# A three-layer perceptron: finer waits for the late tiles, and a second layer with the hidden blocks as weights

## The edit

In the late rounds VectorE computes `w_lo` one tile at a time instead of two, and each transfer's `w_hi` has a semaphore of its own. The loads of the first late round wait for just the tiles that they overwrite, not for whole groups of three, and for ScalarE to have read their inputs. In the second layer blocks of 128 rows of `h1` become the weights (128 columns) and W2 the moving operand, widened by a 33rd column that yields a constant one; the result has rows on the partitions. Four matmuls with a row of ones as weights first put b2 into PSUM. VectorE makes its half of `h1` in two pieces of 256 rows. The last layer is one VectorE operation for each block of 128 rows: ReLU, times Wout (with bout as its 33rd element), summed along the row. TensorE's sum of the low bits moves behind the second layer. The output is stored as 128x4.

```diff
--- before.py
+++ after.py
@@ -37,6 +37,7 @@
     checks = early * slots + LATE_ROUNDS * late_slots
     halves = H1 // P
     blocks = NB // P
+    HE = H2 + 1
     XW = NB + H1
 
     with ExitStack() as ctx:
@@ -61,24 +62,22 @@
         low_sum = sb("low_sum", [P, 1])
         inexact = sb("inexact", [1, 1])
         zeros = sb("zeros", [P, NB], BF16)
-        ones = sb("ones", [P, 1])
+        ones = sb("ones", [P, P])
         table_warm = sb("table_warm", [P, 1])
         held = sb("held", [P, consts.shape[1]])
         h1 = sb("h1", [P, halves, NB])
-        h2 = sb("h2", [blocks * H2, P])
-        y = sb("y", [blocks, P])
+        products = sb("products", [P, blocks, HE])
+        y = sb("y", [P, blocks])
 
         h1_ps = psum("h1_ps", [P, halves, NB])
-        h2_ps = psum("h2_ps", [blocks * H2, NB])
-        y_ps = psum("y_ps", [blocks, NB])
+        h2_ps = psum("h2_ps", [P, blocks, NB])
         inexact_ps = psum("inexact_ps", [1, 1])
 
         b1_sb = held[:, 0:halves]
-        w2_sb = held[:, halves:halves + halves * H2].rearrange("p (m h) -> p m h", m=halves)
-        at = halves + halves * H2
-        wout_sb = held[:, at:at + blocks]
-        b2_sb = held[:, at + blocks:at + blocks + 1]
-        bout_sb = held[0:blocks, at + blocks + 1:at + blocks + 2]
+        w2_sb = held[:, halves:halves + halves * HE].rearrange("p (m h) -> p m h", m=halves)
+        at = halves + halves * HE
+        wout_sb = held[:, at:at + HE]
+        b2_sb = held[0:1, at + HE:at + 2 * HE]
 
         landed = [sem(f"landed{s}") for s in range(slots)]
         late_landed = [sem(f"late_landed{s}") for s in range(late_slots)]
@@ -88,13 +87,13 @@
         ones_set = sem("ones_set")
 
         tiles_ready = sem("tiles_ready")
-        w_hi_ready = sem("w_hi_ready")
...
         x_checked = sem("x_checked")
...
         y_ready = sem("y_ready")
...
@@ -129,12 +128,16 @@
 
         @block.sync
         def _(sp):
-            def free(r, e, n, had):
-
-
-
-                end = -(-(e + n) // had) * had
-                sp.wait_ge(tiles_summed[halves - 1], r * RING + (end + LEAD + 1 - RING))
+            def free(r, e, n):
+
+
+                sp.wait_ge(tiles_summed[halves - 1], r * RING + (e + n + LEAD + 1 - RING))
+
+            def free_of_early(e, n):
+
+
+                sp.wait_ge(x_checked, early * RING - RING + -(-(e + n) // T) * T)
+                sp.wait_ge(tiles_summed[halves - 1], early * RING - RING + (e + n + LEAD))
 
             def load(r, s):
                 sp.dma_start(entries(s * T, T), xw[r * slots + (s + 1)]).then_inc(landed[s], 16)
@@ -148,20 +151,23 @@
                 load(0, s)
             with sp.Fori(1, early) as r:
                 for s in range(slots):
-                    free(r, s * T, T, T)
+                    free(r, s * T, T)
                     load(r, s)
             for k in range(LATE_ROUNDS * late_slots - 1):
                 s = k % late_slots
-                free(early + k // late_slots, s * LATE_T, LATE_T, T if k < late_slots else LATE_T)
+                if k < late_slots:
+                    free_of_early(s * LATE_T, LATE_T)
+                else:
+                    free(early + k // late_slots, s * LATE_T, LATE_T)
                 sp.dma_start(entries(s * LATE_T, LATE_T), late_xw[k]).then_inc(late_landed[s], 16)
 
-            free(rounds - 1, RING - LATE_T, LATE_T, LATE_T)
+            free(rounds - 1, RING - LATE_T, LATE_T)
             sp.dma_start(raw[:, (RING - LATE_T) * XW:RING * XW - H1],
                          late_xw[LATE_ROUNDS * late_slots - 1][:, 0:LATE_T * XW - H1]
                          ).then_inc(late_landed[late_slots - 1], 16)
             sp.dma_start(held[:], consts).then_inc(consts_landed, 16)
 
-            sp.wait_ge(y_ready, 1)
+            sp.wait_ge(y_ready, blocks)
             sp.dma_start(out, y[:]).then_inc(out_stored, 16)
 
             with sp.If(inexact_flag(sp) != 0):
...
@@ -201,20 +207,26 @@
                     last.then_inc(tiles_summed[m], 1)
 
             def sum_flag():
-                return nc.tensor.matmul(inexact_ps[:], low_sum[:], ones[:], start=True, stop=True)
+                return nc.tensor.matmul(inexact_ps[:], low_sum[:], ones[:, 0:1], start=True, stop=True)
+
+            def open_h2():
+                for j in range(blocks):
+                    last = nc.tensor.matmul(h2_ps[:, j, 0:HE], ones[0:1, :], b2_sb, start=True, stop=False,
+                                            skip_group_check=True)
+                return last
 
             def second_layer(n):
+
                 for m in range(halves):
-                    pe.wait_ge(h1_ready[m], n)
                     for j in range(blocks):
-                        last = nc.tensor.matmul(h2_ps[j * H2:(j + 1) * H2, 0:P], w2_sb[:, m, :],
-                                                h1[:, m, j * P:(j + 1) * P], start=(m == 0),
-                                                stop=(m == halves - 1), skip_group_check=True)
-                last.then_inc(h2_summed, 1)
-
-            def last_layer(n):
-                pe.wait_ge(h2_ready, n)
-                nc.tensor.matmul(y_ps[:, 0:P], wout_sb, h2[:], start=True, stop=True).then_inc(y_summed, 1)
+                        if j == 0:
+                            pe.wait_ge(h1_ready[m], 2 * n - 1 if m == halves - 1 else n)
+                        if m == halves - 1 and j == blocks // 2:
+                            pe.wait_ge(h1_ready[m], 2 * n)
+                        last = nc.tensor.matmul(h2_ps[:, j, 0:HE], h1[:, m, j * P:(j + 1) * P], w2_sb[:, m, :],
+                                                start=False, stop=(m == halves - 1), skip_group_check=True)
+                        if m == halves - 1:
+                            last.then_inc(h2_summed, 1)
 
...
@@ -223,11 +235,11 @@
             with pe.Fori(0, rounds) as r:
                 for e in range(RING):
                     multiply(r, e)
+            pe.wait_ge(consts_landed, 16)
+            open_h2()
+            second_layer(1)
             pe.wait_ge(low_summed, 1)
             sum_flag().then_inc(inexact_summed, 1)
-            pe.wait_ge(consts_landed, 16)
-            second_layer(1)
-            last_layer(1)
 
             with pe.If(inexact_flag(pe) != 0):
                 open_sums().then_inc(g_free, 1)
@@ -241,9 +253,9 @@
                                                     raw[:, t * XW:t * XW + NB],
                                                     start=False, stop=False, skip_group_check=True)
                     last.then_inc(g_free, 1)
-                sum_flag().then_inc(g_summed, 1)
+                pe.wait_ge(y_ready, blocks)
+                open_h2().then_inc(g_summed, 1)
                 second_layer(2)
-                last_layer(2)
 
         @block.vector
         def _(dve):
@@ -264,7 +276,7 @@
                 dve.wait_ge(landed[s], r * 16 + 16)
                 round_x(e).then_inc(tiles_ready, 1)
                 round_x(e + 1)
-                dve.wait_ge(w_hi_ready, r * RING + (e + T + LEAD))
+                dve.wait_ge(w_hi_ready[s], r + 1)
                 rest_of_w(e, 1).then_inc(tiles_ready, 1)
                 round_x(e + 2)
                 rest_of_w(e + 1, 2).then_inc(tiles_ready, 1)
@@ -274,10 +286,11 @@
                 dve.wait_ge(late_landed[s], r * 16 + 16 * (1 - early))
                 round_x(e).then_inc(tiles_ready, 1)
                 round_x(e + 1)
-                dve.wait_ge(w_hi_ready, r * RING + (e + LATE_T + LEAD))
-                rest_of_w(e, LATE_T).then_inc(tiles_ready, 1)
-
-            dve.wait_ge(w_hi_ready, LEAD)
+                dve.wait_ge(late_w_hi_ready[s], r + (1 - early))
+                rest_of_w(e, 1).then_inc(tiles_ready, 1)
+                rest_of_w(e + 1, 1)
+
+            dve.wait_ge(first_w_hi_ready, 1)
             nc.vector.tensor_tensor(w_lo[:, (RING - LEAD) * H1:], first_w, w_hi[:, (RING - LEAD) * H1:].bitcast(F32),
                                     ALU.subtract)
             dve.wait_ge(head_landed, 16)
@@ -291,45 +304,47 @@
             def last_half(summed, n):
                 m = halves - 1
                 dve.wait_ge(summed, n)
-                nc.vector.tensor_scalar(h1[:, m, :], h1_ps[:, m, :], b1_sb[:, m:m + 1], 0.0,
-                                        ALU.add, ALU.max).then_inc(h1_ready[m], 1)
-
-            def last_layers(n):
-                dve.wait_ge(h2_summed, n)
-                nc.vector.tensor_scalar(h2[:], h2_ps[:, 0:P], b2_sb, 0.0, ALU.add, ALU.max).then_inc(h2_ready, 1)
-                dve.wait_ge(y_summed, n)
+                for rows in (slice(0, NB // 2), slice(NB // 2, NB)):
+                    nc.vector.tensor_scalar(h1[:, m, rows], h1_ps[:, m, rows], b1_sb[:, m:m + 1], 0.0,
+                                            ALU.add, ALU.max).then_inc(h1_ready[m], 1)
+
+            def last_layer(n):
                 if n > 1:
                     dve.wait_ge(out_stored, 16 * (n - 1))
```

(43 more changed lines are left out.)

## The program it belongs to

```python
# x: (512, 12288) of zeros and ones; H1 = 256, H2 = 32
h1 = jax.nn.relu(jnp.dot(x, W1.T) + b1)
h2 = jax.nn.relu(jnp.dot(h1, W2.T) + b2)
out = jnp.dot(h2, Wout.T) + bout
```

## Where the time went without the edit

| | us |
|---|---|
| time, median of 3 runs | 102.04 (102.04 to 102.06) |
| profiled execution, its own time | 101.99 |
| its span in the trace | 100.2 |
| PE (matmul) busy | 96.1 (96% of the span) |
| PEld (weight load) busy | 69.0 (69%) |
| DVE (VectorE) busy | 70.3 (70%) |
| ACT (ScalarE) busy | 78.0 (78%) |

### Its profile

The page is one execution under the profiler, slowest core; times in us unless marked ns, Lnnn a source line. Parts: engine busy times, 40 slices in busy tenths (PEclk is TensorE's granted clock), DMA queues, the critical chain, the costliest instruction groups (busy, mean ns, idle before and its releaser), DMA issues.

```text
span 100.2 us, 1532 instructions
## 1 busy us (share of the span) xinstructions
PE 96.1 (96%) x416; PEld 69.0 (69%) x416; DVE 70.3 (70%) x163; ACT 78.0 (78%) x113; POOL 0.2 (0%) x4
## 2 busy tenths in 40 slices
PE   5999999999999999999999999999999999999971
PEld 1337766777777777777777777777778888777730
DVE  1147767887777777787777777778787678678741
ACT  5158878988888888898888888889898989989820
POOL 0000000000000000000000000000000000000000
PEclk9999999999999999999999999999999999999999
DMA  2999999999999999999999999999999999999000
GB/s 47 414 435 427 419 427 419 419 423 434 416 416 419 434 434 412 419 419 416 438 430 412 423 416 445 412 423 413 334 407 419 415 424 429 424 410 359 5 3 7
DMA packets 5483, 37.82 MB, mean 377 GB/s; under 512 B 740, under 2 KB 744, under 8 KB 2536
## 3 DMA queue, kind: packets, MB, share of 16 engines
q1 hardware_dynamic: 5480, 37.79, 91.5%
HBM read 37.79 MB, written 0.00 MB: 377 GB/s over the span
## 4 chain that ended last, share of the span: by engine, by line
PE 90%; DMA 5%; DVE 1%; ACT 1%; issue 0%; SPq 0%; ACTq 0%
PE h_ps L199 89%; DMA landing<-xw 5%; PE h_ps L210 1%; ACT h L337 1%; DVE x_r L254 0%; SPq L142 0%; PE y_ps L217 0%; DVE h L299 0%; DVE y L303 0%; ACTq L336 0%
## 5 line engine op out<-in xcount | busy, mean ns | idle before, releaser
L199 PE MATMUL h_ps<-x_r,w_lo 128*128 128x512 f32 x192 | 76.0, 396 | 0.1
L199 PE MATMUL h_ps<-x_r,w_hi 128*128 128x512 f32 x192 | 75.4, 393 | 0.0
L254 DVE CAST x_r<-landing 128x512 fp32r<-128x512 f32 x96 | 37.6, 423 | 17.6 <-DMA landing<-xw 12.7
L199 PEld LDWEIGHTS h_ps<-x_r,w_lo 128*128 128x128 f32 x192 | 36.0, 187 | 18.6 <-DVE w_lo L257 7.6
L323 ACT ACTIVATE low_copy<-landing 128x1536 bf16<-128x1536 uint16 (+1 forms) x36 | 47.7, 1325 | 0.0
L321 ACT ACTIVATE w_hi<-landing 128x768 fp32r<-128x768 f32 (+1 forms) x36 | 28.0, 777 | 15.2 <-DMA landing<-xw 13.0
L199 PEld LDWEIGHTS h_ps<-x_r,w_hi 128*128 128x128 f32 x192 | 36.1, 188 | 4.7
L257 DVE TENSOR_TENSOR w_lo<-landing,w_hi 128x512 fp32r<-128x512 f32 (+1 forms) x60 | 35.0, 583 | 4.2 <-ACT w_hi L321 4.2
L323 ACT ACTIVATION_READ_ACCUMULATOR low_copy<-landing x36 | 6.7, 187 | 0.0
L190 PE MATMUL h_ps<-zeros 128*128 128x512 bf16 x10 | 4.5, 634 | 0.0
L190 PEld LDWEIGHTS h_ps<-zeros 128*128 128x128 bf16 x10 | 1.5, 151 | 2.8 <-issue 2.8
(11 more groups left out here) (13 smaller groups left out, 2.0 us busy)
## 6 DMA issues: line engine op xcount, KB each, us to landing
landing<-xw SPq DMA_DIRECT2D x23, 1152.0 KB, 5.5
landing<-late_xw SPq DMA_DIRECT2D x11, 768.0 KB, 5.9
landing<-xw SPq DMA_DIRECT2D x1, 896.0 KB, 4.9
landing<-late_xw SPq DMA_DIRECT2D x1, 640.0 KB, 6.4
landing<-xw SPq DMA_DIRECT2D x1, 384.0 KB, 3.2
held<-consts SPq DMA_DIRECT2D x1, 36.0 KB, 6.2
out<-y SPq DMA_DIRECT2D x1, 2.0 KB
```

Source lines behind the costliest of these rows:

```text
L199: last = nc.tensor.matmul(h1_ps[:, m, :], w[:, at + m * P:at + (m + 1) * P], x, start=False, stop=False, skip_group_check=True)
L254: return nc.vector.tensor_copy(x_of(x_r, e), raw_x(e))
```

## Measured

Change in run time: +2.0%.

| | before | after |
|---|---|---|
| time, median us | 102.04 | 104.17 |
| profiled execution, its own time, us | 101.99 | 104.38 |
| its span, us | 100.2 | 102.6 |
| DVE busy, us | 70.3 | 70.9 |
| PEld busy, us | 69.0 | 73.3 |

The changed kernel is slower: ratio 1.020, 95% interval 1.018 to 1.022, so 2.1 us.

A forecast was written before the change was run, and what follows sets the result against it. TensorE was taken to bound the first layer and then, through weight loads, the tail. Tail +0.4 us and first layer -0.1, with 0 to 0.2 for the store, were rounded down to +0.25: 102.3 us, range 101.5 to 102.75.

The forecast's parts named there:

- the store: At the kernel's end: storing 128 short rows in place of four costs 0 to 0.2 us more.
- The tail's weight loads: After the first layer: 24 records at roughly 0.11 us, 2.6 us of TensorE, set the tail, which ends 0.4 us later.
- VectorE's last operations: Last layer: four operations of 0.25 us each, from 98.0 us, end at 99.05, against 98.61 before.
- The first layer: First-layer matmuls: earlier late loads and finer w_lo remove only small hesitations between matmuls, a gain of 0.1 us.

## Looking back

### Why the prediction was wrong

- **Main cause: the store.** The prediction allowed 0 to 0.2 us for storing 128 short rows in place of four long ones. That step failed. The changed store alone, put on the old kernel, cost 1.77 us (103.82 against 102.05), and the changed kernel with the old form of store took 102.29 us in place of 104.17. In the traces the store took 2.84 us from its issue to the end of SyncE's wait, in place of 1.21. That is most of the 2.1 us by which the kernel got slower, and puts the time above the predicted range of 101.5 to 102.75.
- **Why the store is late.** Short pieces alone do not do it: four of 16 bytes took 1.17 us from issue to the end of the wait. Nor does a large number of them: sixteen of 128 bytes took 2.85 us. Every late store went out over 16 DMA engines in place of 4, its wait ends with the last engine, and two things made engines late. On the old kernel the core loaded 16 KB of instructions just as the store's packets started: in all four stores over 16 engines there, one engine's packets started only as that load ended, within 0.02 us, and landed 1.6 to 2.0 us after the first engine's. That the load ran on the same engine is inferred from these times. And with 128 pieces of 16 bytes side by side in the output the other engines straggled as well, over 1.3 us, against 0.17 us with the same pieces 512 bytes apart. In the changed kernel's trace the instructions came 0.7 us after the store's last packet, so there the straggling is the cause of the delay. This rests on one trace; no run wrote the pieces apart on the changed kernel.
- The Trainium skill, page "DMA: Bandwidth & Descriptors", section "Why a DMA increments its semaphore by 16 and not by 1", says that each of the up to 16 engines that a transfer uses posts its own increment once its data has landed, and that their number is the largest up to 16 that divides the slowest dimension of both sides. The traces agree: 4 landings of data for 4 rows, 16 for 16 and for 128, and SyncE passed its wait 0.02 us after the last of them.
- **The tail's weight loads: mechanism right, size short.** It was predicted that loads of 128 columns at about 0.11 us a record would make TensorE set the tail and cost 0.4 us. Measured: 24 records in 2.98 us (96.11 to 99.09), 0.124 us each, and 0.65 us more from the start of the last first-layer matmul to the store's issue (3.56 against 2.91). Leaving out b2's eight records shortened that stretch to 3.08 us and the time from 102.29 to 101.93 us, so they lay on the path.
- The Trainium skill, page "TensorE: Matmul & The Clock Gate", section "LDWEIGHTS (loading the stationary operand)", puts a load at its columns divided by 1.2, in ns, whatever the rows, so 107 ns for 128 columns. The trace agrees on the rows: b2's matmuls, with weights of a single row, took 0.125 us a record (1.00 us for 8), W2's, with 128 rows, 0.119 (1.90 for 16). These records, each with its 33 moving columns, lie somewhat over the 107 ns.
- **VectorE's last operations: over-sized.** Four operations of 0.25 us in a row were predicted behind the first block, from 98.0 to 99.05 (by their sum 99.0). They took 0.19 us, and the accumulator's read of 0.08 overlapped their ends; they followed TensorE block by block (98.46, 98.68, 98.90, 99.13), so only one of them lay behind its last matmul at 99.09. This gave back part of the longer loads.
- **The first layer: direction right, gain under-sized.** 0.1 us was allowed for finer waits; alone they made the kernel 0.28 us faster (101.77 us; ratio 0.9962, interval 0.9937 to 0.9986). It is the last late round that got shorter, 10.65 us in place of 10.93: weight loads had waited 46 times for w_lo, 7.6 us in all, and after the change once, and the matmuls then started an even 226 to 227 ns apart. Filling the dip in the loads (396 to 415 GB/s between 70 and 80 us) moved nothing: TensorE's time for the first late round stayed at 10.9 us.
- **Luck.** With the old form of store the changed kernel took 102.29 us, just the 102.3 that was forecast. In part that is luck, as two misses cancel: by the runs the tail cost 0.52 us (102.29 less the 101.77 with the finer waits alone) in place of 0.4, and the first layer gained 0.28 in place of 0.1. That the kernel would get slower was forecast, but for the weight loads and not for the store.
- **The sum.** By the runs: +1.77 (store, on the old kernel), -0.28 (finer waits), +0.52 (the tail) make 2.01 of the measured 2.13 us. On the changed kernel the new store cost 1.88 us (104.17 less 102.29), 0.1 us more; so small a difference lies within the scatter of that kernel's runs (103.82 to 104.38 us in four of five).

Still open: why 16-byte pieces side by side straggle (no run has distances between 16 and 512 bytes), and whether the instructions come behind the store's packets in every execution of the changed kernel; its one trace has it so, and so have the two traces of its tail with the old form of store.

### What to carry to other kernels

Price a layout change to its end, the final store included: a result with rows on the partitions saves a matmul, but its store goes out over 16 DMA engines and ends with the slowest of them. Here 4 rows cost 1.2 us and 16 or 128 rows 2.8 to 3.3, and the whole tail ahead of the store had been 2.9. A matmul with few moving columns is priced by its weight load; here two for each fp32 matmul, 0.12 us each at 128 columns of weights and 33 moving ones.

### What the runs showed of the hardware that was not expected

- On the old kernel, stores of 2 and of 64 KB over 16 engines waited 1.6 to 2.0 us for one engine, whose packets started only as a load of 16 KB of instructions ended (0.9 to 1.4 us of transfer in those traces). Stores over 4 engines were not held up even when the times overlapped: before the change (99.40 to 99.50 us for the store, 99.46 to 100.43 for the instructions, 1.21 us to the end of the wait) and with the finer waits alone (99.04 to 99.14, 99.10 to 100.02, 1.21 us).
- 128 pieces of 16 bytes side by side landed over 1.3 us, not counting the last engine; 512 bytes apart over 0.17 us; four pieces side by side over 0.07 us.
- A store of four pieces of 16 bytes was as quick as one of four pieces of 512: 102.12 us, ratio 1.0007 (0.9990 to 1.0024).
- In the store of 16 pieces of 128 bytes the delayed engine's packets started at 100.23 us, but it landed at 101.33; the last step from packet to landing took 1.1 us there, about 0.3 on the others.
